# Guarding x by sums of squares on ScalarE instead of maxima on VectorE, in an LSTM with a residual solved in sweeps

**Trace summary.** How to read it: one execution, slowest core, us unless ns; L and a number is a source line. 1 busy time by engine, 2 the same in 40 slices (tenths; PEclk the granted TensorE clock), 3 DMA queues, 4 the chain that set the end, 5 groups by cost and what they waited for, 6 DMA issues and landing times.

```text
span 109.7 us, 2024 instructions; the slowest of 8 cores (108.5 to 109.7 us)
## 1 busy us (share of the span) xinstructions
PE 88.5 (81%) x671; PEld 63.4 (58%) x671; DVE 99.7 (91%) x250; ACT 88.8 (81%) x221; POOL 4.1 (4%) x29
## 2 busy tenths in 40 slices
PE   5977997878889888898878988869678986769960
PEld 2443575566557565575656876657555773445750
DVE  0596679999999999999999999999999999998992
ACT  0694895888889888898899987888899999999840
POOL 7330000000000000000000000000000000000000
PEclk9999999999999999999999999999999999999999
DMA  2985700000000000000000000000000000000041
GB/s 72 180 268 85 320 33 0 0 9 3 0 0 0 0 0 6 0 0 0 0 0 6 3 0 0 0 0 6 0 3 0 0 0 0 6 0 0 0 159 35
DMA packets 1742, 3.27 MB, mean 30 GB/s; under 512 B 186, under 2 KB 708, under 8 KB 1732
## 3 DMA queue, kind: packets, MB, share of 16 engines
q1 hardware_dynamic: 1280, 2.36, 7.1%
q10 hardware_dynamic: 452, 0.79, 3.0%
HBM read 2.63 MB, written 0.52 MB: 29 GB/s over the span
## 4 chain that ended last, share of the span: by engine, by line
DVE 57%; ACT 15%; issue 12%; DMA 7%; PE 6%; ACTq 2%; DVEq 0%
DVE cell L499 22%; DVE product L487 8%; DVE H_int L511 7%; DMA wx<-Wx 7%; ACT gates L423 4%; DVE H L515 4%; PE Z L966 4%; ACT tanh_cell L444 3%; DVE delta L540 3%; ACT gates L420 2%; ACT forget L439 2%; DVE delta L527 2%; DVE low_change L585 1%; DVE delta L534 1%; PE Z L298 1%
## 5 line engine op out<-in xcount | busy, mean ns | idle before, releaser
L298 PE MATMUL Z<-delta,wh_round 128*128 128x256 f16 x352 | 46.1, 274 | 12.6 <-DVE delta L540 3.9
L298 PEld LDWEIGHTS Z<-delta,wh_round 128*128 128x128 f16 x352 | 31.5, 98 | 25.8 <-DVE delta L527 8.1
L420 ACT ACTIVATE gates<-Z 128x256 f32<-128x256 f32 (+1 forms) x52 | 19.9, 382 | 4.8 <-PE Z L298 2.9
L426 ACT ACTIVATE gates<-Z 128x512 f16<-128x512 f32 x24 | 14.3, 598 | 1.1 <-PE Z L966 0.9
L499 DVE TENSOR_TENSOR_SCAN cell<-gates,cell,product 128x256 f32<-128x256 f16 (+1 forms) x20 | 14.9, 744 | 0.1
L487 DVE TENSOR_TENSOR product<-gates 128x256 f16<-128x256 f16 (+1 forms) x40 | 13.5, 338 | 1.3 <-ACT gates L426 1.2
L444 ACT ACTIVATE tanh<-cell 128x256 f16<-128x256 f32 x24 | 10.0, 416 | 4.7 <-DVE cell L499 3.8
L499 DVE TENSOR_TENSOR_SCAN cell<-gates,product 128x256 f32<-128x256 f16 (+1 forms) x20 | 13.7, 684 | 0.1
L444 ACT ACTIVATE tanh_cell<-cell 128x256 f32<-128x256 f32 x28 | 11.7, 418 | 2.2 <-DVE cell L499 1.8
L429 ACT ACTIVATE gates<-Z 128x768 f32<-128x768 f32 x16 | 13.0, 813 | 0.0
L511 DVE SCALAR_TENSOR_TENSOR H_int<-gates,tanh 128x256 int16<-128x256 f16 x24 | 9.8, 409 | 0.7 <-ACT tanh L444 0.7
(11 more groups left out here) (94 smaller groups left out, 126.7 us busy)
## 6 DMA issues: line engine op xcount, KB each, us to landing
wh<-Wh SPq DMA_DIRECT2D x2, 512.0 KB, 5.6
wx<-Wx SPq DMA_DIRECT2D x2, 256.0 KB, 5.6
wx<-Wx ACTq DMA_DIRECT2D x2, 256.0 KB, 7.0
x_rows<-x SPq DMA_DIRECT2D x1, 256.0 KB, 3.0
x_rows<-x ACTq DMA_DIRECT2D x1, 256.0 KB, 5.6
out<-y_rows SPq DMA_DIRECT2D x1, 256.0 KB, 2.9
out<-y_rows SPq DMA_DIRECT2D x2, 128.0 KB, 2.1
b_rows<-b ACTq DMA_DIRECT2D x1, 4.0 KB
```

Source lines behind the costliest of these rows:

```text
L298: mm = nc.tensor.matmul(z_of(b, target, g), gate_w(w, k, g, target), moved, start=False, stop=True, skip_group_check=True)
L420: nc.scalar.activation(gate_of(tiles, b, c, G), z_of(b, c, G), ACT.Tanh, scale=DOWN).then_inc(s.gate_done[b][c], 1)
L426: nc.scalar.activation(gate_of(tiles, b, c, I, 2), z_of(b, c, I, 2), ACT.Sigmoid, scale=DOWN).then_inc(s.gate_done[b][c], 1)
```

**Starting point.**

| what | value |
|---|---|
| time, median of 3 runs | 111.55 us (111.07 to 111.72) |
| profiled execution, its own time | 111.57 us |
| its span, slowest core | 109.7 us (cores 108.5 to 109.7) |
| TensorE busy | 88.5 us, 81% |
| VectorE (DVE) busy | 99.7 us, 91% |
| ScalarE (ACT) busy | 88.8 us, 81% |
| share of the chain that ended last | DVE 57%, ACT 15%, issue 12%, DMA 7%, PE 6% |
| granted TensorE clock | 0.9 or more of full speed in every slice |

**Task.**

```
# per core: x is (512, 256), h0 is (256,), Wx and Wh are (256, 1024), b is (1024,)
xW = x @ Wx + b
step t: a = xW[t] + h @ Wh
        i, f, o = sigmoid of its first three quarters, g = tanh of the last
        c = f * c + i * g          (c starts at 0)
        h = o * tanh(c)            (h starts at h0)
out = x + all h
```

**Patch.** The maxima of |x| on VectorE (`dve_x_most`, one reduction over 128x512 for each half) go away. ScalarE instead squares x and sums along the row (`act_x_squares`), in sweep 8, and the limit is squared. In VectorE's sweep 0 the low part of x's second half moves to where the first maximum was, and the two roundings of Wh move up to where the second was. The second scan of the last half stands ahead of an h, and the first product of sweep 1 ahead of the last h. `FILL` counts matmuls on zeros behind each unit's product with x; it falls from 3 to 1 for the third unit and from 1 to 0 for the fourth.

```
-FILL = [0, 0, 3, 1]
+FILL = [0, 0, 1, 0]
...
+    def act_x_squares(act, b):
+
+        nc.scalar.activation(x_square_of[b][:, :], xT[b][:, :, :].rearrange("p k t -> p (k t)"), ACT.Square,
+                             accum_out=squares[:, 3 + b:4 + b]).then_inc(x_squared, 1)
...
-    def dve_x_most(dve, b):
-
-        dve.wait_ge(xT_copied, b + 1)
-        nc.vector.tensor_reduce(squares[:, 3 + b:4 + b], xT[b][:, :, :].rearrange("p k t -> p (k t)"), axis=AX.X,
-                                op=ALU.max, apply_absolute_value=True).then_inc(x_most_found, 1)
...
     def dve_within(dve):
         dve.wait_ge(limits_made, 9)
         dve.wait_ge(wh_squared, 4)
-        dve.wait_ge(x_most_found, BLOCKS)
+        dve.wait_ge(x_squared, BLOCKS)
...
-            limits += BLOCKS * [UP / PART_UP * FP16_MOST] + 4 * [WH_SQUARES] + C * [1.0]
+            limits += BLOCKS * [(UP / PART_UP * FP16_MOST) ** 2] + 4 * [WH_SQUARES] + C * [1.0]
...
                     act_gates(act, main, m, b, c, m < CHEAP, m >= BY_TANH)
+                    if m == LOW_TO and c == 1:
+                        act.wait_ge(xT_copied, b + 1)
+                        act_x_squares(act, b)
                     if m == LOW_TO + 1 and c == 1:
                         act_wh_squares(act, b)
...
             product(0, 0, 0)
             scan(0, 0, 0)
-            dve_x_most(dve, 0)
+            dve_x_low(dve, 1)
             product(0, 0, 1)
             scan(0, 0, 1)
             h(0, 0, 0)
-            dve_x_most(dve, 1)
+            dve_wh_round(dve, 0)
+            dve_delta(dve, 0, 0, 0)
+            dve_wh_round(dve, 1)
             h(0, 0, 1)
+            dve_delta(dve, 0, 0, 1)
             product(0, 1, 0)
             scan(0, 1, 0)
-            dve_delta(dve, 0, 0, 0)
-            dve_wh_round(dve, 0)
-            dve_delta(dve, 0, 0, 1)
-            dve_wh_round(dve, 1)
             product(0, 1, 1)
+            scan(0, 1, 1)
             h(0, 1, 0)
-            scan(0, 1, 1)
             dve_delta(dve, 0, 1, 0)
-            dve_x_low(dve, 1)
+            product(1, 0, 0)
             h(0, 1, 1)
-            product(1, 0, 0)
```

More of the change, by code:

```diff
@@ L132, in lstm_residual @@
     square_of = [sb(f"square_of{n}", [P, 2 * HID], BF16) for n in range(4)]
+    x_square_of = [sb(f"x_square_of{b}", [P, KD * W], BF16) for b in range(BLOCKS)]
     error = [sb(f"error{c}", [P, T]) for c in range(C)]
@@ L200, in lstm_residual @@
     wh_squared = sem("wh_squared")
-    x_most_found = sem("x_most_found")
+    x_squared = sem("x_squared")
     squares_found = sem("squares_found")
```

**After the run.** The kernel now needs 1.3% less time.

| | before | after |
|---|---|---|
| time, median of 6 runs | 111.44 us (111.07 to 111.87) | 110.02 us (109.75 to 110.75) |
| span of the profiled execution, slowest core | 109.7 us | 107.9 us |
| span, middle of the 8 cores | 108.85 us | 107.6 us |
| VectorE busy | 99.7 us, 91% | 98.5 us, 91% |
| ScalarE busy | 88.8 us, 81% | 89.6 us, 83% |

The ratio is 0.9865, 95% interval 0.9829 to 0.9901: faster by 1.1 to 1.9 us.

A forecast was written before the change was run, and what follows sets the result against it. VectorE was taken to bound the kernel where the change acts, busy 91% over the whole span. Terms of -1.3 us (sweep 0) and +0.6 us (sweep 8) summed to -0.7 us, giving 110.85 us, range 110.2 to 111.7.

The forecast's parts named there:

- The gain in sweep 0: VectorE, sweep 0: 2.05 us removed less 0.7 us of new waits, so sweep 1 starts about 1.3 us earlier.
- new waits: Sweep 0: chain product, scan, tanh, h of the last two units stands closer together, put at 0.7 us.
- The removed time: VectorE, sweep 0: 1.36 us for two maxima plus the 0.69 us wait on ScalarE's tanh, 2.05 us.
- The cost in sweep 8: ScalarE's squares in sweep 8 hold VectorE up by 0.83 - 0.15 - 0.1, about 0.6 us.
- the first square: Sweep 8, ScalarE, ahead of a tanh with 0.15 us of idle time before it: holds VectorE up about 0.6 us.
- The second square: Sweep 8, ScalarE: falls beside low_change, where ScalarE has room, and costs nothing.
- The fillers: Sweep 0, TensorE: two of three ahead of the last unit's product go, about 1 us of 1.47 us; gates come early enough.

The follow-up runs named there:

- only the guard moved: Against the kernel before: both maxima of |x| leave VectorE and squares go to ScalarE in sweep 8, order of sweep 0 and fillers kept; 111.41 us, ratio 0.9995.

**Why the forecast had the direction right and the size too small.**

**The main cause, and what was right.** The forecast was a gain of 1.3 us in sweep 0 less a cost of 0.6 us in sweep 8. The kernel became 1.4 us faster (ratio 0.9865, 0.9829 to 0.9901) because in sweep 0 VectorE's waits on ScalarE took in work that stood later, where VectorE is full. On the middle core the stretch from the first product to the first scan of sweep 1 fell from 9.36 to 7.96 us. Taking the two maxima of |x| off VectorE, with the order left alone, left that stretch at 9.36 us and the time at 111.41 us against 111.51 us: freeing the slots won nothing, filling them did. Putting x's second low part back in its old place gave back 0.44 us of the 1.40 us; the rest, 0.96 us, is by subtraction the roundings of Wh with the small moves behind them (a `delta`, the second scan of the last half and the first product of sweep 1), which no run takes apart. It isn't that work less on VectorE is worth nothing: with the two maxima put into sweep 3 that sweep took 8.12 us instead of 6.93 us.

**The gain in sweep 0, forecast 1.3 us, measured 1.40 us.** The sum was 2.05 us removed less 0.7 us of new waits. Both terms were too large, and their errors nearly cancelled, which was luck. The removed time was read from durations and from the slowest core, whose wait ahead of the second h was 0.69 us; the middle core had 0.49 us. And an instruction of 0.68 us moves the next one by only 0.60 to 0.63 us. On the middle core that makes about 0.68 + 0.49 us that could be filled ahead of the second h, and 0.63 us for the low part, in place of the first maximum: 1.80 us. The new waits are the difference to 1.40 us, 0.40 us, in small steps. A `delta` that stands directly behind its h starts 0.44 to 0.46 us after it instead of 0.35 us; the first product of sweep 1 follows its `delta` by 0.20 us instead of 0.12 us, and the last h follows that product by 0.30 us.

**The cost in sweep 8, forecast 0.6 us, measured 0.16 us. This is the step that failed.** It is 0.44 us of the 0.54 us by which the two steps together came out too small (-0.7 us forecast, -1.24 us on the middle core). That the first square delays a tanh and its h was right; the size was not. The forecast took 0.83 us of ScalarE time for a square and its read, 0.15 us of idle time and 0.1 us of margin ahead of the h. Three sizes were off. The pair moves the next tanh by 0.61 us (square at 67.73, tanh at 68.34), since each instruction starts before the last one ends. ScalarE's room was 0.29 us, not 0.15 us: gates to tanh took 0.98 us, and directly behind gates an instruction starts after 0.69 us. So the tanh is late by 0.61 - 0.29 = 0.32 us. With the 0.07 us by which the tanh used to be early (it ended at 70.38, and an h that waits starts about 0.04 us behind the end), the h is late by about 0.25 us; the rows give 0.26 us. Third, VectorE gets 0.10 us back at once, because the next product had waited for gates and no longer does: 0.42 us behind its `delta` before, 0.32 us after. What is left is the 0.16 us: sweep 8 took 7.75 us instead of 7.59 us. The Trainium skill ("ScalarE: Activation LUTs", section "What ACT_TABLE_LOAD costs") has instructions on this engine overlap by about 93 ns when they stand back to back; this trace shows the overlap too, but larger: the gates run from 67.04 for 0.82 us and the square starts at 67.73, an overlap of 0.13 us, and the sums here go by that.

**The second square costs nothing**, as forecast: it stands beside the low part of the change on VectorE. The tanh behind it starts at 71.85, right behind the square's read (71.66 for 0.20 us), and ends at 72.27, 0.45 us ahead of its h at 72.72. From the third scan of sweep 8 on, the scans follow each other as before, by 1.98 us twice and then 1.92 us. Sweep 8 was 7.74 us also with only the guard moved, and 7.59 us with no square at all.

**The fillers.** The forecast let two of them go ahead of the last unit "so the last unit's gates come early enough". That had no weight in sweep 0. With 3 and 1 fillers instead of 1 and 0 the stretch from the first product to the first scan of sweep 1 took 7.95 us, beside 7.96 us, and the time was 110.31 us (ratio 0.9883, 0.9839 to 0.9927, beside 0.9865).

**What stays open.** The traces of the middle cores account for about 1.2 us of the 1.4 us in the times. The interval, 1.1 to 1.9 us, holds both. Over all executions the median span of a core fell by 1.25 us (109.00 to 107.75 us) and the mean of the slowest core's span by 1.4 us (109.66 to 108.25 us), so the rest is in how far the slowest core lies above the others. What does that is not shown.

**What to carry to other kernels.**

In this kernel, removing work paid by what stood behind it: where the next instruction waited for another engine, the freed time became a longer wait, until something from a full stretch was moved in. For small insertions on an in-order engine count from start to start, not durations, and look one step further for a wait that the delay will swallow. Read a wait on several cores before putting it into a sum, since the slowest core may be an odd one.

**What the runs showed of the hardware that was not expected.**

Where the fillers are 1 and 0, some cores lose TensorE's clock in sweep 1. On core 0 of the kernel after, TensorE had half its clock from about 20 to 23 us; core 1 kept it. Busy times by window (PE busy and count, ..., granted clock, DMA share, GB/s), first core 0, then core 1:

```profile
16.00:18.00 2.00, 0.84 (x8) 0.49 (x6) 1.93 (x5) 1.32 (x4) 0.00 (x0) 1.00 0.00 0
...
20.00:22.00 2.00, 2.00 (x11) 1.37 (x10) 1.97 (x6) 1.96 (x7) 0.00 (x0) 0.50 0.05 12
22.00:24.00 2.00, 2.00 (x15) 1.52 (x13) 2.00 (x6) 1.18 (x4) 0.00 (x0) 0.67 0.01 4
24.00:26.00 2.00, 2.00 (x21) 1.78 (x19) 1.80 (x6) 1.61 (x6) 0.00 (x0) 1.00 0.00 0
```

```profile
16.00:18.00 2.00, 1.63 (x14) 0.99 (x11) 1.90 (x6) 1.14 (x4) 0.00 (x0) 1.00 0.00 0
...
20.00:22.00 2.00, 1.63 (x16) 1.34 (x15) 2.00 (x6) 1.87 (x6) 0.00 (x0) 1.00 0.05 12
```

And the matmul that ended the wait ahead of it, on core 0 and then on core 1:

```profile
18.25 0.61 PE L299 MATMUL Z<-delta,wh_round 128*128 128x256 f16 x4 [1.41 <-DVE delta L531]
```

```profile
19.08 1.05 PE L299 MATMUL Z<-delta,wh_round 128*128 128x256 f16 x8 [1.41 <-DVE delta L531]
```

The clock of 0.50 is 1.2 GHz of 2.4 GHz. TensorE had stood idle for 1.41 us before, waiting for the change of h. That wait alone does not decide it: all eight cores of this execution had it, 1.41 us each, and only core 0 lost the clock; in the kernel before, core 2 waited 1.63 us ahead of its first matmul with `delta` (at 17.57) and kept a mean clock of 1.000. Core 0's sweep 1 took 7.13 us, the others' 6.79 us: a loss of 0.34 us, which no later sweep gives back. It cost this execution nothing, as core 0 had started its first product first (10.85 us) and was still the first to end (107.4 us). Over the six executions the cores with the drop spanned 107.9 us in the mean and the others 107.8 us. The Trainium skill ("TensorE: Matmul & The Clock Gate", section "What's actually happening") has a gate that goes by how busy the engine has been, with only these two levels; the trace agrees on the two levels, with 0.50 from 20 to 22 us and 1.00 from 16 to 18 and from 24 to 26 us. Why core 0 and not another one is not shown.

How often: a core's mean granted clock of 0.984 marks the drop (each profiled core with it had a longer sweep 1, by 0.15 to 0.35 us). It stood in 7 of 48 core executions of the kernel after, in 25 of 80 with the low part put back, and in 14 of 80 with the maxima in sweep 3. With 3 and 1 fillers it stood in none: 0 of 200 of the kernel before, 0 of 80 with the guard alone moved, and 0 of 32 with the kernel after and its old fillers. So the fillers don't move the stretch up to the first scan of sweep 1, but they seem to keep the clock up: the pair that differs in them alone is 7 of 48 against 0 of 32. Whether they are worth it was not shown: 110.31 us with them and 110.02 us without, in overlapping intervals.
